# Attention weights and values as high and low f32r parts

### What does this kernel compute?

```python
scores = jnp.sum(q[dst] * k[src], axis=-1) * scale
scores = scores + (edge_weight[:, None] @ we + be)[:, 0]
seg_max = jax.ops.segment_max(scores, dst, num_segments=n)
exp_s = jnp.exp(scores - seg_max[dst])
denom = jax.ops.segment_sum(exp_s, dst, num_segments=n)
attn = exp_s / jnp.maximum(denom[dst], 1e-12)
message = v[src] * attn[:, None]
out = jax.ops.segment_sum(message, dst, num_segments=n)
x = layer_norm(x + out + linear(x, ws, bs), g1, b1)
ffn = linear(jax.nn.gelu(linear(x, w_ff1, b_ff1)), w_ff2, b_ff2)
x = layer_norm(x + ffn, g2, b2)
...
idx = jnp.argmax(xf @ router_w.T + router_b, axis=-1)
h = jax.nn.relu(jnp.einsum('nd,ndh->nh', xf, W1[idx]) + b1[idx])
out = jax.nn.relu(jnp.einsum('nh,nhd->nd', h, W2[idx]) + b2[idx])
```

### Which lines change?

The value product of a block of weights P and values V becomes P_hi V_hi + P_hi V_lo + P_lo V_hi in f32r. ScalarE's copy of the transposed weights writes P_hi, and a new subtraction on VectorE writes P_lo. GpSimd makes V_hi and V_lo (and adds the bias bv) during 25 of the 32 turns of the steps, in three operations a turn. V_hi and V_lo stand beside each other, so that one product with 512 columns takes both, and one with 256 columns adds P_lo V_hi. The skip rows go to DRAM with the queries and come back two tiles ahead, the sum of a tile goes to DRAM, and all sums are read back at the end of attention. The weighting by A is cut from one operation into seven. The first two transposes of a tile move in between the scores of the tile after; exclusion (-BIG where A is 0) stays on VectorE, now two tiles ahead at the end of a tile.

```diff
-        q_dram = nc.dram_tensor("q_dram", [NT, P, KH * TILE], F32)
+        q_dram = nc.dram_tensor("q_dram", [NT, P, KH * TILE + D], F32)
+        y_dram = nc.dram_tensor("y_dram", [N, D], F32)
...
-        V_buf = sb("V", [P, NT * D])
+        with nc.sbuf_tensor("V", [P, NT * D], F32) as V_buf, nc.sbuf_tensor("late", [P, NT * D], F32) as late:
+            pass
+        v_parts = sb("v_parts", [P, 2, NT * D], F32R)
         V = V_buf[0:TILE, :].rearrange("p (t d) -> p t d", d=D)
-        x1 = sb("x1", [TILE, NT, D])
+        x1 = kT[:, :, :, :].rearrange("p k j l -> p (k j l)")[0:TILE, :].rearrange("p (t d) -> p t d", d=D)
...
+            def load_skip(t):
+                if t >= 2:
+                    sp.wait_ge(o_used, t - 1)
+                sp.dma_start(skip_in[:, t % 2, :], q_v[0:TILE, t, KH * TILE:KH * TILE + D]).then_inc(skip_got[t % 2], 16)
+            def store_y(t):
+                sp.wait_ge(x1_ready, t + 1)
+                sp.dma_start(y_v[:, t, :], y_out[:, t % 2, :]).then_inc(y_stored[t % 2], 16)
...
+            def value_parts(step, t):
+                v = node_tile(V, t)
+                hi, lo = (v_parts[0:TILE, w, bass.ds(t * D, D)] for w in (1, 0))
+                if step == 0:
+                    pool.sem_inc(pool_mark, 1)
+                    nc.gpsimd.tensor_tensor(v, v, row["bv"][0:TILE, :], ALU.add).then_inc(v_split, 1)
+                elif step == 1:
+                    pool.wait_ge(v_split, 3 * t + 1)
+                    pool.sem_inc(pool_mark, 1)
+                    nc.gpsimd.tensor_copy(hi, v).then_inc(v_split, 1)
+                else:
+                    pool.wait_ge(v_split, 3 * t + 2)
+                    pool.sem_inc(pool_mark, 1)
+                    nc.gpsimd.tensor_tensor(lo, v, hi.bitcast(F32), ALU.subtract).then_inc(v_split, 1)
+            V_AT = (3, 7, 11)
+            assert all(j % LOADG in OWN for j in V_AT)
...
+            def skip_bias(t, s, u):
+                pool.wait_ge(skip_got[s], 16 * (u + 1))
+                pool.sem_inc(pool_mark, 1)
+                nc.gpsimd.tensor_tensor(skip_in[:, s, :], skip_in[:, s, :], row["bs"][0:TILE, :], ALU.add).then_inc(skip_set, 1)
...
-                    nc.scalar.copy(PT[0:TILE, s, j:j + n, :], bank[4 + g % 2][0:TILE, 0:n * TILE].rearrange(
+                    nc.scalar.copy(p_hi[0:TILE, (s + g) % 2, 0:n, :], bank[4 + g % 2][0:TILE, 0:n * TILE].rearrange(
                         "p (n d) -> p n d", n=n)).then_inc(pt_ready, 1)
...
+            def weight_rest(t, s, g):
+                j, n = TRG[g]
+                dve.wait_ge(pt_ready, len(TRG) * t + g + 1)
+                slot = (s + g) % 2
+                V_.tensor_tensor(p_lo[0:TILE, slot, 0:n, :], bank[4 + g % 2][0:TILE, 0:n * TILE].rearrange(
+                    "p (n d) -> p n d", n=n), p_hi[0:TILE, slot, 0:n, :].bitcast(F32), ALU.subtract).then_inc(p_split, 1)
...
+                    if b in EARLY_TR and not (isinstance(t, int) and t == 0):
+                        weight_rest(t - 1, 1 - s, EARLY_TR.index(b))
...
-            def weigh(t, s, u):
-                dve.wait_ge(e_ready, t + 1)
-                V_.tensor_tensor_reduce(out=Z[0:TILE, s, :], in0=Z[0:TILE, s, :], in1=A_sb[0:TILE, s, :], scale=1.0,
-                                        scalar=0.0, op0=ALU.mult, op1=ALU.add, accum_out=den[:, s:s + 1]).then_inc(p_ready, 1)
+            def weigh(t, s, b):
+                c, n = SCH[b]
+                dve.wait_ge(e_ready, len(SCH) * t + b + 1)
+                V_.tensor_tensor_reduce(out=Z[0:TILE, s, c:c + n], in0=Z[0:TILE, s, c:c + n], in1=A_sb[0:TILE, s, c:c + n],
+                                        scale=1.0, scalar=0.0, op0=ALU.mult, op1=ALU.add,
+                                        accum_out=den_parts[:, s, b:b + 1]).then_inc(p_ready, 1)
+            def mix(t, s, u):
+                last = isinstance(t, int) and t + 1 >= NT
+                for g in range(0 if last else len(EARLY_TR), len(TRG)):
+                    weight_rest(t, s, g)
+                    if not last:
+                        weigh(t + 1, 1 - s, g - len(EARLY_TR))
+                    if g == len(EARLY_TR) and not (isinstance(t, int) and t + 2 >= NT):
+                        query_rest(t + 2, s, u + 1)
+                if not last:
+                    for b in range(len(SCH) - len(EARLY_TR), len(SCH)):
+                        weigh(t + 1, 1 - s, b)
+                if not (isinstance(t, int) and t + 2 >= NT):
+                    exclude(t + 2, s, u + 1)
+            def first_weigh(t, s, u):
+                if isinstance(t, int) and t == 0:
+                    for b in range(len(SCH)):
+                        weigh(0, 0, b)
             def back(t, s, u):
+                late_tile = isinstance(t, int) and t >= NT - 2
                 b_ord.begin(t)
-                dve.wait_ge(p_ready, t + 1)
-                b_ord(V_.tensor_scalar(has[:, s:s + 1], den[:, s:s + 1], 0.0, None, ALU.is_gt))
+                dve.wait_ge(p_ready, len(SCH) * (t + 1))
+                b_ord(V_.tensor_reduce(den[:, s:s + 1], den_parts[:, s, :], AX, ALU.add))
                 b_ord(V_.tensor_scalar_max(rden[:, s:s + 1], den[:, s:s + 1], 1e-37))
                 b_ord(V_.reciprocal(rden[:, s:s + 1], rden[:, s:s + 1]))
                 dve.wait_ge(attn_done, t + 1)
-                V_.scalar_tensor_tensor(yt[:, :], bank[6 + s][0:TILE, 0:D], rden[:, s:s + 1], node_tile(x1, t),
+                dve.wait_ge(skip_set, t + 1)
+                b_ord(V_.scalar_tensor_tensor(yt[:, :], bank[6 + s][0:TILE, 0:D], rden[:, s:s + 1], skip_in[:, s, :],
+                                              ALU.mult, ALU.add))
+                if not late_tile:
+                    wait_from(dve, y_stored[s], 16 * u)
+                y = node_tile(x1, t) if late_tile else y_out[:, s, :]
+                V_.scalar_tensor_tensor(y, bank[6 + s][0:TILE, D:2 * D], rden[:, s:s + 1], yt[:, :],
                                         ALU.mult, ALU.add).then_inc(o_used, 1)
                 dve.wait_ge(o_used, t + 1)
-                b_ord(V_.scalar_tensor_tensor(yt[:, :], row["bv"][0:TILE, :], has[:, s:s + 1], yt[:, :], ALU.mult, ALU.add))
-                b_ord(V_.tensor_tensor(node_tile(x1, t), yt[:, :], row["bs"][0:TILE, :], ALU.add), dve_mark)
-                b_ord(V_.bn_stats(st_tile(st1, t), node_tile(x1, t)))
+                dve.sem_inc(dve_mark, 1)
+                b_ord(V_.bn_stats(st_tile(st1, t), y))
                 dve.sem_inc(x1_ready, 1)
                 b_ord.end()
...
-            pipeline(dve, (guard, 1), (back, 3), (early_statistics, 2), (later_query_rest, 0), (weigh, 1), (exclude, 0))
+            pipeline(dve, (guard, 1), (first_weigh, 1), (mix, 2), (back, 2), (early_statistics, 2))
...
+            def transpose_weights(t, s, g):
+                j0, n = TRG[g]
+                pe.wait_ge(p_ready, len(SCH) * t + g + 1)
+                wait_from(pe, p_split, len(TRG) * t + (g - 1 if g >= 2 else 0))
+                for j in range(n):
+                    ins = tr(bank[4 + g % 2][0:TILE, j * TILE:(j + 1) * TILE],
+                             Z[0:TILE, s, (j0 + j) * LO:(j0 + j) * LO + TILE], ident[0:TILE, 0:TILE])
+                ins.then_inc(tr_ready, 1)
...
+                        transpose_weights(t - 1, 1 - s, EARLY_TR.index(b))
...
-                pe.wait_ge(p_ready, t + 1)
                 def weigh(g):
                     j0, n = TRG[g]
-                    pe.wait_ge(pt_ready, len(TRG) * t + g + 1)
+                    pe.wait_ge(p_split, len(TRG) * t + g + 1)
+                    slot = (s + g) % 2
                     for j in range(j0, j0 + n):
-                        ins = mm(bank[6 + s][0:TILE, 0:D], PT[0:TILE, s, j, :], V[:, j, :], start=(j == 0), stop=(j == NT - 1))
+                        c = slice(j * D, (j + 1) * D)
+                        whole = (bank[6 + s][0:TILE, 0:2 * D], p_hi[0:TILE, slot, j - j0, :], v_parts[0:TILE, :, c])
+                        rest = (bank[6 + s][0:TILE, D:2 * D], p_lo[0:TILE, slot, j - j0, :], v_parts[0:TILE, 1, c])
+                        for o, w, v in ((whole, rest) if j == 0 else (rest, whole)):
+                            ins = mm(o, w, v, start=(j == 0 and o is whole[0]), stop=(j == NT - 1 and o is whole[0]))
                     return ins
-                for g, (j0, n) in enumerate(TRG):
-                    wait_from(pe, pt_ready, len(TRG) * t + (g - 1 if g >= 2 else 0))
-                    for j in range(n):
-                        ins = tr(bank[4 + g % 2][0:TILE, j * TILE:(j + 1) * TILE],
-                                 Z[0:TILE, s, (j0 + j) * LO:(j0 + j) * LO + TILE], ident[0:TILE, 0:TILE])
-                    ins.then_inc(tr_ready, 1)
-                    if g:
-                        weigh(g - 1)
+                if isinstance(t, int) and t == 0:
+                    pe.wait_ge(v_split, 3 * NT)
+                if isinstance(t, int) and t == NT - 1:
+                    for g in range(len(EARLY_TR)):
```

(160 more changed lines are left out.)

5 lines of the change are left out of this document (2 added, 3 removed).

### What did one profiled run look like?

The page is one execution under the profiler, slowest core; times in us unless marked ns, Lnnn a source line. Parts: engine busy times, 40 slices in busy tenths (PEclk is TensorE's granted clock), DMA queues, the critical chain, the costliest instruction groups (busy, mean ns, idle before and its releaser), DMA issues.

```text
span 1660.4 us, 40803 instructions
## 1 busy us (share of the span) xinstructions
PE 1514.6 (91%) x9862; PEld 1315.6 (79%) x9862; DVE 1070.7 (64%) x2995; ACT 921.9 (56%) x2928; POOL 726.0 (44%) x1149
## 2 busy tenths in 40 slices
PE   5979999999999999995999999999999979964977
PEld 5968888988898898894888888888888869953544
DVE  7735888888888888885455554555445557984221
ACT  4748999999999999982333333333333335530111
POOL 0046777777777777770011110111101006743554
PEclk9989999999999999997999999999999989976787
DMA  8263444444444444446221112211222121114662
GB/s 193 39 179 80 108 110 111 108 113 108 111 111 109 112 107 112 109 114 149 83 83 68 66 75 83 80 67 67 78 83 76 63 58 33 61 62 141 184 183 81
DMA packets 220683, 164.30 MB, mean 99 GB/s; under 512 B 45887, under 2 KB 212748, under 8 KB 217411
## 3 DMA queue, kind: packets, MB, share of 16 engines
q1 hardware_dynamic: 189690, 96.79, 23.7%
q0 software_dynamic: 16544, 57.40, 9.9%
q10 hardware_dynamic: 14400, 9.55, 2.0%
HBM read 82.33 MB, written 85.50 MB: 101 GB/s over the span
## 4 chain that ended last, share of the span: by engine, by line
PE 67%; DVE 14%; issue 9%; DMA 4%; DVEq 2%; another core or an unknown queue 2%; ACT 2%; POOL 1%; ACTq 0%; POOLq 0%; SPq 0%
PE bank L1527 17%; PE bank L1494 13%; PE bank L1515 13%; DVE arena L1157 7%; DVE arena L1130 4%; PE bank L1534 4%; PE bank L1478 3%; PE bank L1559 3%; PE bank L1415 3%; PE bank L1567 3%; DMA arena<-rows_dram,arena 2%; PE bank L1628 1%; DMA arena<-adj,gidx 1%; PE bank L1420 1%
## 5 line engine op out<-in xcount | busy, mean ns | idle before, releaser
L833 ACT ACTIVATE arena<-bank,tables 128x128 f32<-128x128 f32 x2048 | 562.7, 377 | 43.8 <-PE bank L1478 43.1
L1494 PEld LDWEIGHTS bank<-arena 128*125 128x125 f32 x4096 | 536.4, 188 | 62.3 <-ACT arena L833 40.2
L1494 PE MATMUL bank<-arena 128*125 128x128 f32 x4096 | 559.5, 275 | 22.0 <-DVE arena L1130 12.5
L667 POOL TENSOR_SCALAR arena<-iota_row,held 128x125 f32<-128x125 f32 x768 | 466.1, 621 | 131.9 <-PE bank L1494 129.0
L1157 DVE SCALAR_TENSOR_TENSOR arena<-arena,tables,bank 125x128 f32<-125x128 f32 x1023 | 350.8, 343 | 94.0 <-DVE arena L1157 90.4
L859 ACT COPY arena<-bank 125x500 f32<-125x500 f32 (+1 forms) x175 | 90.8, 533 | 381.9 <-PE bank L1534 381.9
L1527 PE MATMUL bank<-V,arena 125*125 125x256 f32 x1250 | 297.5, 383 | 5.6 <-ACT arena L859 5.6
L1130 DVE TENSOR_TENSOR arena<-iota_row,tables 128x250 f32<-128x250 f32 x640 | 268.1, 419 | 8.9 <-issue 8.8
L1527 PEld LDWEIGHTS bank<-V,arena 125*125 125x125 f32 x1250 | 224.0, 189 | 38.1 <-ACT arena L859 10.3
L687 POOL COPY gidx<-arow 125x1 uint32 (+1 forms) x25 | 37.4, 1497 | 462.8 <-DVE wk_sb L1198 462.8
L1198 DVE CUSTOM_DVE_ANT_0 arena<-arena 125x3200 f32<-125x3200 f32 x25 | 87.3, 3493 | 222.6 <-ACT arena L842 222.6
(11 more groups left out here) (240 smaller groups left out, 1602.8 us busy)
## 6 DMA issues: line engine op xcount, KB each, us to landing
adj<-arena SPq DMA_DIRECT2D x256, 224.0 KB
adj<-arena SPq DMA_DIRECT2D x256, 26.0 KB
q_dram<-arena ACTq DMA_DIRECT2D x25, 125.0 KB
wq_sb<-q_dram SPq DMA_DIRECT2D x25, 125.0 KB, 7.8
rows_dram<-tables SPq DMA_DIRECT2D x25, 125.0 KB
rows_dram<-x SPq DMA_DIRECT2D x25, 125.0 KB
arena<-term_rows SPq DMA_DIRECT2D x192, 8.0 KB
V<-in_x SPq DMA_DIRECT2D x5, 560.0 KB
```

What stands on the lines that cost most here:

```text
L667: ins = nc.gpsimd.tensor_scalar(Xs[:, j % STAGES, k, :], iota_row[:, 0:TILE], held[:, h, c:c + 1], None, ALU.is_equal)
L833: ins = nc.scalar.activation(Ys[:, q, k, :], dist_bank(j)[:, k * LO:(k + 1) * LO], ACT.Relu, scale=nval_tab[:, bass.ds(i, 1)])
L1494: ins = mm(o, Xs[:, j % STAGES, k, :], Ys[:, j % STAGES, k, :], start=(k % SUB == 0), stop=(k % SUB == SUB - 1))
```

### How long did it take before?

| | us |
|---|---|
| median of 3 executions | 1660.16 (1659.12 to 1660.52) |
| the profiled execution, its own time | 1662.12 |
| its span in the profile | 1660.4 |
| TensorE busy | 1514.6 (91%) |
| VectorE busy | 1070.7 (64%) |
| ScalarE busy | 921.9 (56%) |
| GpSimd busy | 726.0 (44%) |
| the steps | about 110 to 740 us |
| attention | about 770 to 1350 us |
| one attention tile, from the first copy of its transposed weights (1000.19 us) to that of the next tile (1023.28 us) | 23.1 |

### What happened to the run time?

Faster: a run takes 3.3% less time than it did.

The changed kernel takes 1605.19 us (median of 8 executions, 1603.14 to 1608.76) against 1659.84 us for the kernel before, timed beside it. The ratio is 0.9672, with a 95% interval of 0.9658 to 0.9686: faster by 3.3%, about 54 us. The profiled executions have spans of 1606.4 and 1660.4 us, 54.0 us apart.

The account below looks back on a forecast made before the run. The prediction took TensorE to set the pace in attention. It summed 1660 - 54 + 20 + 8 = 1634 us, expected somewhat smaller waits and said 1630 us, range 1604 to 1656.

Parts of the forecast that it names:

- The term of the value products: Attention, TensorE's path: a block falls from 0.43 to 0.345 us, saving 2.2 us a tile, 54 us in 25 tiles.
- the wait where tiles meet: Attention, between tiles: TensorE waits about 0.8 us a tile while VectorE does guards, maximum and back part; 20 us given back.
- The charge of 8 us for the rest: 4 us for disturbed one-hots in the steps, 4 us for first and last tile and rows through DRAM.
- The other side, slower through waits for VectorE: Attention: copy, subtraction and interleaved weighting do not hide, TensorE waits 3.5 us a tile, near 1702 us; slower 0.10.
- The estimate of 16 to 17 us of VectorE in a tile: Attention: VectorE's work with subtractions and split weighting comes to 16 to 17 us of about 21, so it fits.
- the thin margin: Attention, each group of weights: about 1.7 us from transpose through copy and subtraction, against 1.8 us of covering TensorE work.

### Why was the prediction right, and where its terms were off?

The forecast was faster with 84%, at 1630 us in a range of 1604 to 1656 us. The kernel got faster, and the 1605.19 us measured lie only 1.2 us above the lower bound. The direction and its cause, a cheaper value product on TensorE's path, were right. Two terms of the sum were off by about 10 us and 34 us in opposite directions, so that the range held is in part luck.

**The main cause is the cheaper value product.** The kernel is bound by TensorE in attention, and the two f32r products of a block (125x125 weights) take less of its time than the one f32 product did. Four blocks of weights cost 1.40 us in place of 1.73 us. With the new schedule kept and the value products alone put back to f32, the kernel took 1650.15 us (ratio to the kernel before 0.9939), which gives back 44 us of the 54 us gained.
**The term of the value products was too large: 54 us forecast, 44 us measured.** The prediction took 0.43 us a block before and 0.345 us after, at an assumed pace of 0.115 us for 256 columns. That pace is right where products follow each other, as two lines of the changed kernel's timeline show (start us, length us):

```profile
1003.89 0.28 PE L1669 MATMUL bank<-v_parts,p_lo 125*125 125x256 f32 x1
...
1004.01 0.39 PE L1669 MATMUL bank<-v_parts,p_hi 125*125 125x512 f32 x1
```

The next start is 0.12 us later. Where the products follow a group of transposes it does not hold:

```profile
1003.11 0.60 PE L1635 MATMUL bank<-ident,arena 125*125 125x125 f32 x4
...
1003.46 0.36 PE L1669 MATMUL bank<-v_parts,p_lo 125*125 125x256 f32 x1
...
1003.66 0.39 PE L1669 MATMUL bank<-v_parts,p_hi 125*125 125x512 f32 x1
```

There the first product takes 0.20 us. Over a whole tile the chain gives 8.94 / 25 = 0.36 us a block, not 0.345 us, against 10.86 / 25 = 0.43 us with f32 in the same schedule: 1.92 us a tile. The period fell by 1.78 us through f32r alone (22.57 to 20.79 us), not by 2.2 us; the rest of the difference is a wait in every second tile, told below.

**The term that failed is the wait where tiles meet: 0.8 us a tile, 20 us in all, was to be given back, and 0.57 us a tile, 14 us, was won.** The prediction expected TensorE to wait there for the low parts, because VectorE still has the guards, the maximum and the back part to do. But the change moves the first two groups of transposes in between the scores of the next tile, where 1.4 us and more of TensorE's other work cover both the copy and the subtraction: for low parts TensorE idled 2.2 us in the whole run, and not at all from 850 to 1250 us. With those transposes put back to the start of the value part the kernel took 1636.6 us, 29 us more; the chain had 0.58 us of copy and 0.69 us of subtraction in each tile, and TensorE idled 0.94 us for them. Without the subtraction at all (the low part of the weights left out) it took 1600.87 us: what the subtraction costs, with everything around it, is about 7 us, give or take 5.

The prediction also gave the new order no gain. It said that TensorE hardly rests in the kernel before, and TensorE idles only 0.23 us a tile there. But the pause costs more than its idle time: the first group of value products behind it took 1.99 us, and 1.78 us where the early transposes had taken the pause away. With the new schedule and f32 products a tile took 22.57 us, not 23.14 us.

**The charge of 8 us for the rest was somewhat too large.** The value parts on GpSimd cost the steps 0.7 us, against 4 us charged. The first and last tiles and the rows through DRAM, charged with 4 us, cost about 5 us: 25 tiles at 23.14 - 20.79 us would have given 58.7 us, and the two spans differ by 54.0 us. Sending skip rows and sums through DRAM does not show in the chain of the steady tiles.

**The other side, slower through waits for VectorE, was nearer than 10% made it look.** The estimate of 16 to 17 us of VectorE in a tile was good (315.9 / 400 x 20.8 = 16.4 us), and so was the thin margin between the way of a group through copy and subtraction and the work that covers it. In the changed kernel's timeline a group's low part is ready at 1005.03 us, and its product starts at 1005.30 us (in brackets the idle time before an operation, in us, and what ended it):

```profile
1004.35 0.68 DVE L1269 TENSOR_TENSOR p_lo<-bank,p_hi 125x500 fp32r<-125x500 f32 x1 [0.18 <-ACT p_hi L948]
...
1005.30 0.36 PE L1669 MATMUL bank<-v_parts,p_lo 125*125 125x256 f32 x1
```

With each subtraction made twice, some 4 us more of VectorE in a tile, the kernel took 1662.23 us, as long as the kernel before: the whole gain was gone although VectorE still had 13% of its time free.

The sum with measured terms, in spans of the profile: 1660.4 - 44.5 for f32r (25 x 1.78) - 14.3 for the schedule in the tiles (25 x 0.57) + 4.7 for everything else = 1606.3 us, against 1606.4 us. The last term is not measured by itself; it is what the two spans leave over.

### What carries over to other kernels?

Where TensorE is the chain and runs f32, two f32r products that share their weights or their values can be cheaper than one f32 product, but price them from a whole group with the transposes around it, not from the pace of the best pair. The parts have to be made somewhere, and what matters is not whether the engine that makes them has time left but whether each part is ready before TensorE wants it: look for other TensorE work to put between a transpose and its use, above all at the start of a tile. Before adding a wait to the sum, read the waits that the chain already has at that place, since a new order of work may take them away; and read the engine's own idle time beside them, since a wait of 0.59 us in the chain was 0.23 us of idle TensorE here.

### What did the runs show that was not expected?

One VectorE task cost TensorE some 7 us in one tile. The statistics of the first 23 tiles, a chain of small dependent operations, were made in the last tile's slack before; with the back part one tile earlier they stand ahead of the guards of the last tile. The maximum of tile 24 starts 27.7 us after that of tile 23 (1250.7 to 1278.3 us), not 20.8 us. The timeline of the changed kernel there, VectorE and then TensorE:

```profile
1264.63 0.20 DVE L1065 TENSOR_TENSOR mean<-wv_sb 125x23 f32<-125x23 f32 x1
...
1269.42 0.18 DVE L1079 TENSOR_TENSOR rstd<-rstd,dif 125x23 f32<-125x23 f32 x1
1269.83 0.69 DVE L1284 CUSTOM_DVE_ANT_0 arena<-bank,arena 125x512 f32<-125x512 f32 x1 [0.22 <-DVE rstd L1079]
```

```profile
1270.59 0.79 PE L1651 MATMUL bank<-k_hi,q_hi 128*125 128x512 f32 x1 [4.49 <-DVE wk_sb L1284]
```

TensorE stood still for 4.49 us, and the six score products behind it took 2.92 us in the chain where they take 1.39 us in a steady tile: the granted clock was 0.50 from 1270.5 to 1275 us. A kernel with the statistics moved back was not run, so what they cost in the end is only read from the trace.

TensorE does wait for VectorE in the steady tiles, but little. From tile 6 on, every second tile of the changed kernel takes about 21.05 us and the others 20.65 us; in the longer ones TensorE idles 0.19 us for the guards (at 995.45 us) and starts up again behind it. That is 0.14 us a tile over the 21 periods. Without the subtraction the tiles alternate in the same way (20.87 and 20.5 us), with f32 products less (22.63 and 22.53 us), and the kernel before by 0.1 us. Why every second tile is not known from these runs.

The ends of attention show TensorE's two clock levels. In the kernel before, TensorE waited 2.68 us before the transposes of the last tile, until VectorE's undivided weighting (3.49 us) was done, and the windows around it have the granted clock (the window in us; busy us and instructions of PE, PEld, DVE, ACT and POOL; then the clock as a share of full speed, the DMA share and GB/s):

```profile
1324.60:1336.00 11.40, 11.31 (x61) 10.08 (x62) 1.99 (x6) 6.45 (x13) 0.00 (x0) 1.00 1.05 239
1340.20:1342.20 2.00, 1.92 (x9) 1.78 (x9) 1.76 (x6) 0.58 (x1) 0.00 (x0) 0.50 0.04 8
1342.20:1346.50 4.30, 4.30 (x13) 3.57 (x13) 3.52 (x18) 0.58 (x1) 0.00 (x0) 0.50 0.00 0
1346.50:1357.00 10.50, 10.50 (x57) 9.17 (x55) 1.23 (x8) 2.57 (x5) 0.00 (x0) 1.00 0.00 0
```

The clock was 0.50 of full speed (1.2 GHz) for some 6 us, and four blocks of value products took 3.66 us in the chain in place of 1.73 us; from 1346.5 us on it was 1.00 again. The Trainium skill, "TensorE: Matmul & The Clock Gate", Part 1, says that the chip throttles by default and that activity releases the throttle; this trace agrees, with the numbers beside it.
